# Angle rounding on ScalarE, and the last image's second LayerNorm and logits moved into the expert stage of an image tower

## The edit

- In `th`, ScalarE writes angle + large number (a copy with a bias) where VectorE rounded with two additions. VectorE then takes the number away and subtracts the angle in one operation for each half. The result has the other sign, and the sine's scale is negated.
- The two buffers of the expert tiles and what the second LayerNorm uses lie in memory kept for both blocks. The buffers share the image's input buffer; tiles 0 and 1 are loaded in the mixer's `grey` piece of the last image.
- Stage D of the last image is left out of the mixer. In the expert block, VectorE computes its statistics before `x_lo(0, 0)` and the normalized rows after; TensorE transposes them between the second and third part of tile 0's `l1`, ScalarE copies them, and TensorE makes the logits after the transposes of tile 1. The first half of the routing now stands behind `front(0, 0)`. The last rows are stored from the expert block, ahead of the load of tile 2.

```diff
--- before.py
+++ after.py
@@ -92,7 +92,7 @@
         xd = nc.dram_tensor("x_rows", (NTOK + T, W), F32).ap()
         sd = nc.dram_tensor("slot_table", (P * NHALF, 2), F32).ap()
 
-        keep = Arena([scratch[:, 0:2600]])
+        keep = Arena([scratch[:, 0:8960]])
         ident = keep.take(P, F32)
         logits = keep.take(NT * NE, F32)
         tok_no = keep.take(NT, F32)
...
         m["grey_sems"] = [root.enter_context(nc.semaphore(n)) for n in (
             "image_in", "halo_in", "grey_red", "grey_green", "grey_done", "grey_hi", "grey_lo")]
         m["s_lo"] = root.enter_context(nc.semaphore("mixer_weights_lo"))
+        m["s_xtile"] = [root.enter_context(nc.semaphore(f"x_tile_in{r}")) for r in range(2)]
         setup_block(nc, m, x, consts, taps, edge_taps, w_in, w_out, bias_row, d_row, w_gate)
         mixer_block(nc, m, x, w_ffn)
         expert_block(nc, m, consts, w_ffn, out)
+
+
+def kept_memory(a, m):
+
+    small = lambda n: a.take(2 * n, F32).rearrange("p (m n) -> p m n", m=2)
+    m["wg"] = a.take(KC * NE, F32).rearrange("p (k e) -> p k e", k=KC)
+    m["halfs"] = a.take(2, F32)
+    m["ximg"] = a.take(6 * W, F32).rearrange("p (c m w) -> p c m w", c=3, m=2)
+    m["xt"] = [m["ximg"][:, r] for r in range(2)]
+    m["hout"] = a.take(2 * W, F32).rearrange("p (m w) -> p m w", m=2)
+    m["xn"] = a.take(2 * W, F32).rearrange("p (m w) -> p m w", m=2)
+    m["xnT"] = a.take(2 * W, F32).rearrange("p (k t) -> p k t", k=KC)
+    m["stat2"], m["mv2"], m["rs2"] = small(6), small(2), small(1)
 
 
...
@@ -401,6 +409,8 @@
                     ahead = {"A": 2, "B": 1, "C": 0, "D": -1}[STAGE.get(name, "B")]
                     if isinstance(s, int) and not 0 <= s + ahead < NIMG:
                         continue
+                    if STAGE.get(name) == "D" and isinstance(s, int) and s == NIMG:
+                        continue
                     if name in ("grey", "split") and isinstance(s, int) and s == -2:
                         continue
                     pieces[name](s + ahead, (p + ahead) % 2)
@@ -428,6 +438,11 @@
                 copy_halo(sp, m)
                 if not (isinstance(b, int) and b + 1 >= NIMG):
                     load_image(sp, m, x, b + 1)
+                else:
+                    sp.wait_ge(s_xnout, 16 * 2)
+                    for r in range(2):
+                        sp.dma_start(m["xt"][r], m["xd"][r * T:(r + 1) * T, :].rearrange("(m p) w -> p m w", p=P)).then_inc(
+                            m["s_xtile"][r], 16)
 
             def w(b, p):
 
@@ -460,8 +475,8 @@
             sp.dma_start(m["sd"].rearrange("(p j) c -> p (j c)", p=P), m["slot_init"]).then_inc(s_xfill, 16)
             program(sp, dict(split=grey, w=w, px=px, t3=t3))
 
-            sp.wait_ge(s_hout, 16 * NIMG)
-            sp.wait_ge(s_xnout, 16 * NIMG)
+            sp.wait_ge(s_hout, 16 * (NIMG - 1))
+            sp.wait_ge(s_xnout, 16 * (NIMG - 1))
             sp.wait_ge(s_xfill, 16 * 5)
 
         @block.scalar
@@ -543,9 +558,17 @@
                     A(m["sz"][p][:, mt], R2[:, :], ACT.Silu, scale=inv).then_inc(s_sz, 1)
                 return piece
 
+            def th(b, p):
+                wait(act, s_bt, b)
+                wait(act, s_ct, b)
+                act.wait_ge(s_th, b + 1)
+                t3 = m["turn"].rearrange("p (n t) -> p n t", n=2)
+                for i, bk in ((0, R0), (1, R1)):
+                    A(t3[:, i], bk[:, :], ACT.Copy, bias=MAGIC * S_Q).then_inc(s_rnd, 1)
+
             def sin(b, p):
                 act.wait_ge(s_fr, b + 1)
-                A(m["turn"], m["turn"], ACT.Sin, scale=TWO_PI / S_Q).then_inc(s_sin, 1)
+                A(m["turn"], m["turn"], ACT.Sin, scale=-TWO_PI / S_Q).then_inc(s_sin, 1)
 
             def cg(b, p):
                 act.wait_ge(s_gp, b + 1)
@@ -581,7 +604,7 @@
                 A(m["xnT"], R1[:, :].rearrange("p (k t) -> p k t", k=KC), ACT.Copy).then_inc(s_ntc, 1)
 
             program(act, dict(grey=grey, split=split, conv=conv, h0=h0, uT=uT, w=w, pa=pa, pb=pb, pc=pc, px=px, cg=cg, z0=z(0),
-                              z1=z(1), sin=sin, t1=t1, t3=t3,
+                              z1=z(1), th=th, sin=sin, t1=t1, t3=t3,
                               **{f"k{j}": pair(j) for j in range(4)}))
 
         @block.gpsimd
@@ -764,15 +787,9 @@
 
             def th(b, p):
                 t3 = m["turn"].rearrange("p (n t) -> p n t", n=2)
-                wait(dve, s_bt, b)
-                wait(dve, s_ct, b)
-                nw(s_th, b)
-
-                for i, bk in ((0, R0), (1, R1)):
-                    TS(t3[:, i], bk[:, :], MAGIC * S_Q, -MAGIC * S_Q, ALU.add, ALU.add).then_inc(s_rnd, 1)
                 for i, bk in ((0, R0), (1, R1)):
                     dve.wait_ge(s_rnd, 2 * b + i + 1)
-                    last = TT(t3[:, i], bk[:, :], t3[:, i], ALU.subtract)
+                    last = STT(t3[:, i], t3[:, i], -MAGIC * S_Q, bk[:, :], ALU.add, ALU.subtract)
                 last.then_inc(s_fr, 1)
 
...
@@ -1205,9 +1222,12 @@
         s_ti, s_step, s_diff, s_exp, s_chosen, s_sums, s_slots, s_table = (sem(n) for n in (
             "tile_numbers_in", "route_step", "logit_gap", "gap_exp", "chosen", "rank_sums", "slots_known", "table_known"))
         s_on = sem("ffn_waits_parted")
+        s_nst, s_nmv, s_neps, s_nrs, s_nxn, s_nt, s_ntc, s_nlg, s_nlgc, s_nout = (sem(n) for n in (
+            "last_stats", "last_mean_var", "last_eps", "last_rstd", "last_xn", "last_xnT_psum", "last_xnT_sbuf",
+            "last_logits_psum", "last_logits_sbuf", "last_rows_stored"))
         a = Arena([m["rest"]])
         pair = lambda ap: ap.rearrange("p (m w) -> p m w", m=2)
-        xt = [pair(a.take(2 * W, F32)) for _ in range(2)]
+        xt = m["xt"]
         xT = [[a.take(KC * T, F16).rearrange("p (k t) -> p k t", k=KC) for _ in range(2)] for _ in range(2)]
         hs = [a.take(512, F32) for _ in range(2)]
         hT = [[a.take(HC * T, F16).rearrange("p (c t) -> p c t", c=HC) for _ in range(2)] for _ in range(2)]
@@ -1280,14 +1300,16 @@
                 at = late0 + k * n_w
                 sp.dma_start(stage[k % 2], w_ffn[:, at:at + n_w]).then_inc(s_wst[k % 2], 16)
 
-            load(0, 0, 0)
             h_tile(0)
-            load(1, 1, T)
             slice_(0)
             h_tile(1)
+            sp.wait_ge(s_nxn, 2)
+            sp.dma_start(rows(m["h_dram"], NTOK - T), m["hout"]).then_inc(s_nout, 16)
+            sp.dma_start(rows(m["xd"], NTOK - T), m["xn"]).then_inc(s_nout, 16)
+            load(2, 0, 2 * T)
             slice_(1)
             sp.dma_start(rt["tile_no"], consts[:, K_TI:K_TI + NX]).then_inc(s_ti, 16)
-            load(2, 0, 2 * T)
+            sp.wait_ge(s_nout, 32)
             for i in range(2, S1):
                 if i + 1 < S1:
                     load(i + 1, (i + 1) % 2, (i + 1) * T)
@@ -1336,6 +1358,12 @@
                     pool.indirect_dma_start(m["h_dram"], col(ids, 2 * (i - S1) + h), ysb[i % 2][:, h, :], None,
                                             compute_op=ALU.add).then_inc(s_add, 16)
 
+            pool.wait_ge(s_nmv, 1)
+            nc.gpsimd.tensor_scalar(m["rs2"], m["mv2"][:, :, 1:2], EPS, None, ALU.add).then_inc(s_neps, 1)
+            pool.wait_ge(s_neps, 1)
+            nc.gpsimd.tensor_tensor(m["rs2"], m["rs2"], m["halfs"].rearrange("p (m o) -> p m o", m=2),
+                                    ALU.pow).then_inc(s_nrs, 1)
+            pool.wait_ge(s_nout, 32)
             pool.wait_ge(s_slots, 1)
             for t in range(NT):
                 for k in range(2):
@@ -1389,7 +1417,13 @@
                     A(ff[0][:, bass.ds(k * n_w + late0, n_w)], stage[q], ACT.Copy, scale=S_FW).then_inc(s_wh, 1)
 
             x_hi(0, 0)
-            step(0, 0)
+            for n in range(4):
+                silu(0, n)
+                h_hi(0, 0, n)
+                if n == 1:
+                    act.wait_ge(s_nt, 1)
+                    A(m["xnT"], PRE[:, :].rearrange("p (k t) -> p k t", k=KC), ACT.Copy).then_inc(s_ntc, 1)
+            x_hi(1, 1)
             act.wait_ge(s_diff, 1)
             A(rt["egap"], rt["gap"], ACT.Exp).then_inc(s_exp, 1)
             for i in range(1, 4):
@@ -1455,9 +1489,22 @@
                 front(i, r)
                 y_sorted(i - 1, 1 - r)
 
+            for mt in range(2):
+                v_.bn_stats(m["stat2"][:, mt, :], m["hout"][:, mt, :]).then_inc(s_nst, 1)
+            for mt in range(2):
+                dve.wait_ge(s_nst, mt + 1)
+                last = v_.bn_aggr(m["mv2"][:, mt, :], m["stat2"][:, mt, :])
+            last.then_inc(s_nmv, 1)
             x_lo(0, 0)
+            dve.wait_ge(s_nrs, 1)
+            for mt in range(2):
+                v_.tensor_scalar(m["xn"][:, mt, :], m["hout"][:, mt, :], m["mv2"][:, mt, 0:1], m["rs2"][:, mt, :], ALU.subtract,
+                                 ALU.mult).then_inc(s_nxn, 1)
+            front(0, 0)
+            dve.wait_ge(s_nlg, 1)
```

(34 more changed lines are left out.)

## The computation

```python
h = edges(x)                                     # grey, 3x3 convolutions, absolute values
h = h + mamba3(layernorm(h))
#   theta = cumsum(tanh(angles) * dt * pi)       # rotation angles
#   rc, rs = cos(theta), sin(theta)              # rotate B and C
#   y = scan over tokens; out = ((y + D * x) * silu(z)) @ w_out.T
xn = layernorm(h)                                # the second LayerNorm
logits = xn @ gate_w.T                           # 8 experts, the best 2 per token
h = h + shared(xn) + sum(gate[e] * expert_e(xn)) # each: silu(xn @ w1.T) @ w2.T
```

## Baseline

| what | value |
|---|---|
| median of 3 runs | 1288.55 us (1283.28 to 1289.45) |
| the profiled execution: own time, span | 1285.63 us, 1283.6 us |
| TensorE matmul busy | 1154.4 us, 90% |
| VectorE busy | 795.6 us, 62% |
| ScalarE busy | 695.8 us, 54% |
| GpSimd busy | 492.4 us, 38% |

### Its profile

How to read it: one execution, slowest core, us unless ns; L and a number is a source line. 1 busy time by engine, 2 the same in 40 slices (tenths; PEclk the granted TensorE clock), 3 DMA queues, 4 the chain that set the end, 5 groups by cost and what they waited for, 6 DMA issues and landing times. The chain is left out here.

```text
span 1283.6 us, 29043 instructions
## 1 busy us (share of the span) xinstructions
PE 1154.4 (90%) x9822; PEld 990.2 (77%) x9823; DVE 795.6 (62%) x1515; ACT 695.8 (54%) x1288; POOL 492.4 (38%) x531
## 2 busy tenths in 40 slices
PE   1688988898988899889767999999999999999998
PEld 1476777677777677777656999899989999999997
DVE  6578889888888888888737664333333333433332
ACT  2556655666655666666426765544444444444443
POOL 0223434333434433343302775144444444444421
PEclk9889889998888999899769999999999999999999
DMA  4111022222022222112122552122222222223325
GB/s 170 42 59 43 34 74 76 75 74 66 13 68 74 74 74 74 37 38 65 51 99 74 198 197 85 51 43 47 46 48 48 47 49 49 49 49 49 57 42 164
DMA packets 61987, 88.97 MB, mean 69 GB/s; under 512 B 8882, under 2 KB 52578, under 8 KB 61874
## 3 DMA queue, kind: packets, MB, share of 16 engines
q1 hardware_dynamic: 44290, 65.64, 15.6%
q0 software_dynamic: 17072, 20.61, 9.8%
q10 hardware_dynamic: 576, 2.09, 0.4%
HBM read 56.41 MB, written 26.88 MB: 65 GB/s over the span
## 5 line engine op out<-in xcount | busy, mean ns | idle before, releaser
L323 PE MATMUL bank<-scratch,ffn_lo 128*128 128x256 f16 x1008 | 276.2, 274 | 0.0
L1369 ACT ACTIVATE scratch<-bank 128x512 f32<-128x512 f32 x220 | 130.9, 595 | 261.4 <-PE bank L323 245.6
L1415 DVE SCALAR_TENSOR_TENSOR scratch<-scratch 128x512 f16<-128x512 f32 x220 | 152.5, 696 | 172.3 <-ACT scratch L1374 172.3
L321 PE MATMUL bank<-scratch,ffn_hi 128*128 128x256 f16 x880 | 241.2, 274 | 7.0 <-DVE scratch L1408 7.0
L321 PE MATMUL bank<-ffn_hi,scratch 128*128 (+1 forms) x880 | 239.9, 273 | 3.5 <-DVE scratch L1423 3.5
L322 PE MATMUL bank<-scratch,ffn_hi 128*128 128x256 f16 x880 | 241.1, 274 | 0.0
L322 PE MATMUL bank<-ffn_lo,scratch 128*128 (+1 forms) x880 | 239.9, 273 | 0.0
L323 PE MATMUL bank<-ffn_hi,scratch 128*128 (+1 forms) x880 | 239.9, 273 | 0.0
L1336 POOL DMA_INDIRECT h_sum<-scratch x78 | 125.7, 1611 | 206.8 <-DVE scratch L1430 194.9
L321 PE MATMUL bank<-scratch 128*128 128x256 f16 (+3 forms) x512 | 149.8, 304 | 27.4 <-PEq L178 24.1
L322 PE MATMUL bank<-scratch 128*128 128x256 f16 (+3 forms) x512 | 150.6, 303 | 0.0
(11 more groups left out here) (216 smaller groups left out, 2513.4 us busy)
## 6 DMA issues: line engine op xcount, KB each, us to landing
scratch<-in_x SPq DMA_DIRECT2D x16, 768.0 KB, 5.9
scratch<-in_w_ffn SPq DMA_DIRECT2D x16, 640.0 KB
ffn_lo<-in_w_ffn SPq DMA_DIRECT2D x16, 512.0 KB, 5.0
h_sum<-ffn_lo SPq DMA_DIRECT2D x16, 256.0 KB, 4.3
x_rows<-ffn_lo SPq DMA_DIRECT2D x16, 256.0 KB, 4.4
scratch<-x_rows SPq DMA_DIRECT2D x16, 256.0 KB
scratch<-h_sum SPq DMA_DIRECT2D x16, 256.0 KB, 3.0
ffn_hi<-scratch SPq DMA_DIRECT2D x8, 448.0 KB, 6.2
```

The lines of the kernel that those rows point to most:

```text
L321: pe.matmul(out, a[0], b[0], start=start, stop=False, skip_group_check=True)
L323: return pe.matmul(out, a[1], b[0], start=False, stop=stop, skip_group_check=True)
L1369: A(hs[n % 2], H[n][:, :], ACT.Silu, scale=inv1).then_inc(s_silu, 1)
L1415: STT(hT[r][1][:, c, :], hs[n % 2].rearrange("p (c t) -> p c t", c=2), S_FH, hT[r][0][:, c, :], ALU.mult, ALU.subtract).then_inc(s_hl, 1)
```

## Timing with the edit

The edit saved 1.2% of the run time.

| what | before | after |
|---|---|---|
| median | 1289.0 us of 4 runs (1283.28 to 1291.8) | 1273.22 us of 4 runs (1272.12 to 1277.25) |
| ratio after to before | | 0.9883, 95% interval 0.9849 to 0.9916 |
| the profiled execution: own time, span | 1285.63, 1283.6 us | 1277.25, 1275.5 us |

The change takes 15 us by the ratio (11 to 19). The profiled pair is 8 us apart: the profiled run of after is the longest of its four, and that of before is 3 us shorter than its median. Runs of the same code differ together with TensorE's granted clock. In 31 runs of the kernel before, measured beside the experiments, the mean clock of a run goes from 0.940 to 0.956, and by a line fitted through them 0.01 less goes with 6.8 us more. Gains are given by the ratio to the runs of the kernel before that were measured beside each kernel, and so differ by a microsecond or two from differences of the medians.

What follows compares the result with a forecast made beforehand. TensorE was taken to pace the mixer but run dry once an image on a chain through VectorE; 9.5 us there plus 5 at the border, about 14.5, gave 1274 us, 8 times in 10 between 1259 and 1283.

Steps and rivals of the forecast that it cites:

- The mixer, 9.5 us forecast: Mixer: rounding on ScalarE shortens TensorE's wait in each of 16 images, 9.5 us of the total gain.
- The chain: Mixer, each image: VectorE's rounding and subtraction, ScalarE's sine, VectorE's rotations and next LayerNorm, then TensorE's transposes, which idled 1.43 us.
- forecast 0.6 us: Mixer, each image: sine starts 0.6 us sooner, not 1.28, as ScalarE's two copies then bind; 0.8 us of TensorE's wait stays.
- over 16 images that is 9 to 10 us: Mixer: the 0.6 us arrives at TensorE's transposes in every image and sums to 9 to 10 us.
- The border, 5 us forecast: From mixer to expert block: an earlier first tile, less added transposes and routing no longer hidden, leaves about 5 us.
- 9.4 us sooner for the first products: Border: with the tile already loaded, its first products start at about 657.9 instead of 667.29, 9.4 us sooner.
- 1.1 for four transposes: Border: four more transposes come between the first tile's products and cost 1.1 us.
- 3 for the routing's first half: Border: some 3 us of VectorE's routing no longer hides under the first tile's products; the delay counts where TensorE waits for VectorE.
- The other side: Mixer: moved waits lower the clock by 0.05 of full, some 2 us more an image, ending near 1303; slower had 0.05.

## Looking back

### Why the prediction was right in its total, and off in its two parts

The forecast was 1274 us and 14.5 us of gain; measured were 1273.22 us and 15 us (11 to 19). That the two agree so closely is luck: the forecast for the mixer was too large and that for the border too small, and the misses cancel. The two parts measured one by one come to 12.6 us; the 2.4 us to the whole lie within its interval.

**The mixer, 9.5 us forecast, 4.9 measured.** The chain was read rightly: moving the rounding to ScalarE lets the sine start earlier (forecast 0.6 us, traced 0.72), and TensorE's wait for the first LayerNorm of the image after shrinks. That the start of the sine decides was shown by putting ScalarE's rounding copies behind its other two: VectorE had the same work, the sine came 1.96 us later than in the changed kernel, and the kernel took 1286.36 us, by the ratios 15 us more. Whether VectorE's shorter work adds something by itself was not measured.

The step that failed is the multiplication "over 16 images that is 9 to 10 us". It took saved wait for saved time. With the rounding change alone the kernel gained 4.9 us (2.3 to 7.5). In its trace TensorE idled 12.1 us less in twelve images, but was busy 8.0 us longer with the same matmuls, as more of them ran at 1.2 GHz: before, half of the images had a granted clock of 0.91 and nearly all others 0.95, and with the rounding moved eleven of twelve had 0.91. At an equal clock of 0.91 an image took 38.26 us before, 37.49 with the rounding alone and 37.77 with the whole change, so 0.5 to 0.8 us less, around the forecast 0.6. The forecast named the clock as its way to the slower side and left it out of the sum.

The two traces overstate the clock's part, as their clocks over the whole run differ by 0.013 (0.952 and 0.939), those of all runs by 0.006 on average (31 runs of before at 0.948, ten at 0.942). By the line through the 31 runs, 6.8 us for 0.01, the 0.006 cost some 4 us. This is an estimate from runs that differ by themselves; with it the rounding is worth some 9 us at an equal clock.

That filling TensorE's idle time holds the clock up, and that this is worth time, was shown by throwaway matmuls at two waits of the kernel before: the mixer's clock went from 0.93 to 0.98 and the kernel took 11.3 us less. The Trainium skill's page "TensorE: Matmul & The Clock Gate", section "HAM oscillation — how this bites in real kernels", tells of a kernel whose waits between bursts make the clock drop again each time, a cost paid once for each burst. The rows here agree in that the clock falls in image after image (0.91 or 0.95).

That the rounding itself lowers the clock by a rule is not shown. The saved wait doesn't vanish whole: the wait ahead of the first score-times-x product, right behind, grew from 1.33 to 1.81 us in most images, and in nine of twelve the clock fell within 1 us of its end, with no other wait over 0.5 us near. But it also fell once where TensorE had not waited at all for 12 us. The kernel with both the rounding moved and the matmuls added (1280.37 us) didn't settle it: there the clock fell in every second image, and why stays open too.

**The border, 5 us forecast, 7.7 measured.** With the border change alone the kernel took 1278.99 us, 7.7 us less than before (4.4 to 11.1, so that the forecast 5 lies inside), and the traces of the whole change give 7.7 as well. The forecast was 9.4 us sooner for the first products, less 1.1 for four transposes, less 3 for the routing's first half. From the last residual to the first products it went from 12.9 to 3.1 us, 9.9 sooner. The routing cost 2.9 us, as forecast. The term that was mis-sized is that of the transposes, since the sum took the rest of the first tile as unchanged: from the tile's first product to the end of VectorE's work beside it, it took 10.7 us before and 10.0 after, transposes included. TensorE left 1.2 GHz 3.1 us after the first product, where before it took 5.4 us, and the four added transposes ran at 2.4 GHz and took 0.60 us, not the 1.1 of the row at 1.2 GHz. So 9.9 + 0.7 - 2.9 = 7.7.

Of the border's gain, the early load alone is worth some 2 us: 1281.17 us with the load and the rounding against 1282.78 with the rounding alone, which is not clear of the intervals, and 2.2 us from residual to first products in the traces. Moving the second LayerNorm and the logits beside the first tile is worth the rest.

**The other side.** The forecast gave a lower clock 0.05 of full across the mixer, and 1303 us. The mixer's clock did fall in the traces, from 0.93 to 0.92 with the whole change and to 0.91 with the rounding alone, so by 0.01 to 0.02 and not by 0.05.

The main cause of the measured 15 us: two waits of TensorE got shorter. The one at the border gave 7.7 us in all. The one for the first LayerNorm fell by about 1 us in each image, of which about half came back as matmuls at the lower clock, and 4.9 us were left.

### What to carry to other kernels

Ask of a moved operation which engine starts its next link sooner, and by how much: here 1.28 us off the busiest helper engine was worth 0.7 us of an earlier start, and the same relief went with a loss of 8 us where the start came 1.2 us later. A wait of TensorE that is saved a hundred times over a kernel isn't saved time until its clock is known to stay; compare stretches of equal granted clock, and price the clock as a term of the sum. Where one stage ends alone and the next begins alone, lay the tail of the one beside the head of the other, as here, where that was worth more than the early load of the next stage's data (8 us against some 2).

### What the runs showed of the hardware that was not expected

- More work took less time: 22 more matmuls of 256 columns for each image made the kernel 11.3 us faster, as the granted clock rose from 0.93 to 0.98.
- The price of the same filling turns on the clock: TensorE was busy 36.9 us in a filled image at 0.91 and 33.0 in the next one at 1.00; the second has 7 matmuls fewer of 293, which explains a small part of it.
- The clock fell to 1.2 GHz once (for 3.4 us, with the rounding alone) after 12 us in which TensorE had been busy throughout.
- Runs of the same kernel before spread from 1281.55 to 1293.31 us in one series, so that one pair of traces put the mixer's gain at 0.4 us, where 10 runs with the change and 31 without put it at 4.9.
- ScalarE rounds two blocks of 128x512 from PSUM by a copy with a bias in 1.09 us, VectorE with two additions in 1.28 us; VectorE's subtraction stays at 1.28 us with the third operand.
